# Attention with the sums, the widening, the weighing and the output of a tile one turn later, and the statistics of two layers joined in the next stage

## Chip, core and metric

One core of a Trainium2 chip runs the whole program. The metric is the device time of one execution in microseconds (us). The profile calls the engines PE (matrix products), ACT (activations, one operand stream), DVE (vector work), POOL (vector work and gathers) and SP (which only issues transfers here).

## What is computed

Four pairs of a cross-attention-like layer and a feed-forward layer, each with a layer norm in front and a gate behind, run over x of 32 x 128 tokens with 128 features. Layers 1, 2 and 3 (l1x, l2x, l3x) attend from each sequence of 128 tokens to its 77 context tokens with 16 heads of 8 features. The lines that matter for the change:

```python
def _layernorm(x, axis=-1, eps=1e-05):
    m = jnp.mean(x, axis=axis, keepdims=True)
    v = jnp.var(x, axis=axis, keepdims=True)
    return (x - m) / jnp.sqrt(v + eps)
...
    attn = jnp.einsum('bhtd,bhsd->bhts', qh, kh) * scale
    attn = jax.nn.softmax(attn, axis=-1)
    ctx = jnp.einsum('bhts,bhsd->bhtd', attn, vh)
    ctx = ctx.transpose(0, 2, 1, 3).reshape(bsz, t, H * D)
    out = ctx @ out_w.T + out_b
...
    x = x + jnp.tanh(g_xattn[1]) * _L1_xattn_ref(_layernorm(x, axis=-1), ctx_1024, ctx_1024, ...)
    x = x + jnp.tanh(g_ffn[1]) * _L1_ffn_ref(_layernorm(x, axis=-1), ...)
    x = x + jnp.tanh(g_xattn[2]) * _L2_xattn_ref(_layernorm(x, axis=-1), ctx_1024, ...)
    x = x + jnp.tanh(g_ffn[2]) * _L2_ffn_ref(_layernorm(x, axis=-1), ...)
    x = x + jnp.tanh(g_xattn[3]) * _L3_xattn_ref(_layernorm(x, axis=-1), ctx_1024, ctx_1024, mask, ...)
```

## The kernel before

The program is a row of stages with a barrier of all engines between two of them: concat_linear, quantised_ffn, attention l1x, route_scores and experts (l1f), combine_project and attention l2x, sine_ffn (l2f), attention l3x, token_choice (l3f). x stays in on-chip memory throughout, as 32 tiles of 128 tokens, one per sequence. Each engine runs its own list of instructions in the written order, and semaphores hold an instruction until what it needs is done.

The function `attention` writes each engine's list by a loop over turns k. One tile passes through these steps, each a small function in the code:

- PE: score (L608, in l3x after the mask products L602) into the four score banks of PSUM, of which there is one set; AHEAD = 2 tiles ahead of the turn.
- DVE: row maximum (L720), subtraction (L725) into one of four buffers of weights. This empties the score banks.
- ACT: exponent (L673) in place.
- POOL: two folds (L554, L555, L559) that add the 77 columns into fewer; DVE: `total` (L741) adds the rest, `invert` (L747) takes the reciprocal.
- PE: `turn` (L621) transposes the weights; ACT: `keep_turned` (L681) copies them out of PSUM.
- ACT: `widen` (L687) spreads the reciprocals; PE: `turn_share` (L626) transposes them.
- PE: `weigh` (L643) multiplies weights and values; ACT: `keep_heads` (L694) copies the heads and the shares out of PSUM together; POOL: `heads` (L565) multiplies the two.
- PE: `output` (L651), ACT: `keep_out` (L700), POOL: `add` (L578) adds the result to x; in l1x and l3x `add_bias` (L571) adds the bias.
- DVE: `spread` (L753, `bn_stats`) and `joined` (L757, `bn_aggr`) make the mean and variance of the new tile for the layer norm of the next stage.

Before, PE's turn k is weigh(k-1), output(k-2), turn_share(k-1), turn(k), score(k+2); ACT's is widen(k-1), keep_heads(k-1), keep_out(k-2), keep_turned(k), exponent(k+1); POOL's is folds of k, heads(k-1), bias(k), add(k-2); DVE's is maximum and subtraction of k+1, spread(k-3), total(k), joined(k-3), invert(k). The loop has 34 turns (35 on DVE). After the last exponent ACT takes a square root of one column (L714), so that the table of square roots is loaded for the next stage.

Weights pass four buffers, everything else two. `weigh` of a tile writes the PSUM range that `keep_heads` of the tile before reads, and its bank is shared with the output; it also waits until the output two tiles back has been copied.

Keys and values come by SP: `load_keys` (L469) issues 16 transfers and `load_values` (L477) 6, for a group of four tiles, two groups being held. For the third group (j = 2) and later, the keys wait until all tiles of the group two before are scored, the values until those are weighed. SP's list is keys(2), values(2), keys(3), values(3), and so on, to group 7.

The class `Norm` serves the layer norms of other stages: `stats(c)` makes the statistics of a chunk of tiles (4, 4, 8, 8, 8), `root` (ACT, L127) and `scales` (DVE, L132 and L137) turn them into factor and shift, `centre` (L150) applies them, `turn` (L159) transposes, `keep` (L164) copies. With `ready=True` the statistics come from the attention stage in front; `stats` does nothing then, and `root` waits for nothing.

Of the kernel before, what the change touches and what calls it, by code (L numbers as in the profile page):

```python
# [21 lines left out]
P = 128  # L22
# [58 lines left out]
class Norm:  # L81
# [5 lines left out]
    def __init__(self, nc, ctx, t, stage, s, dst, who, bank=0, ring=True, banks=2, chunks=CHUNKS, like=None, ready=False, rows=None):  # L87
        self.t, self.dst, self.who, self.bank, self.ring, self.banks = t, dst, who, bank, ring, banks
        self.at = [slice(sum(chunks[:c]), sum(chunks[:c + 1])) for c in range(len(chunks))]
        self.ready = ready  # L90
        self.stat, self.var_ready, self.rooted, self.recip, self.scaled = (
            s.one("stat"), s.one("var_ready"), s.one("rooted"), s.one("recip"), s.one("scaled"))
        self.normed = {e: s.one(f"normed_{e}") for e in sorted(set(who))}
        self.turned, self.kept = s.one("turned"), s.one("kept")
        self.rows, self.ranked = rows, s.one("ranked")
        if like is not None:
            self.st, self.mv, self.rstd, self.shift = like.st, like.mv, like.rstd, like.shift
            return
        if ready:
            self.mv = t["mv"]  # L100
        else:
            self.st = ctx.enter_context(nc.sbuf_tensor(stage + "_st", [P, NT, 6], F32))
            self.mv = ctx.enter_context(nc.sbuf_tensor(stage + "_mv", [P, NT, 2], F32))
        self.rstd = ctx.enter_context(nc.sbuf_tensor(stage + "_rstd", [P, NT], F32))
        self.shift = ctx.enter_context(nc.sbuf_tensor(stage + "_shift", [P, NT], F32))
# [10 lines left out]
    def tiles(self, v, first, last):  # L116
        for n in range(first, last):
            v.bn_stats(self.st[:, n, :], self.t["x"][:, n * P:(n + 1) * P]).then_inc(self.stat, 1)
        for n in range(first, last):
            v.wait_ge(self.stat, n + 1)  # L120
            v.bn_aggr(self.mv[:, n, :], self.st[:, n, :]).then_inc(self.var_ready, 1)
# [358 lines left out]
def attention(nc, t, d, layer, gate_at, bias_v=False, bias_out=False, masked=False, router=None):  # L480
# [14 lines left out]
    with ExitStack() as ctx:  # L495
# [12 lines left out]
        stat, var_ready, st = s.one("stat"), s.one("var_ready"), ctx.enter_context(nc.sbuf_tensor(layer + "_st", [P, 2, 6], F32))  # L508
# [40 lines left out]
        def _(pool):  # L549
# [30 lines left out]
            for k in range(NT + 2):  # L580
                if k < NT:
                    fold_once(k)
                    fold_again(k)
                if 1 <= k <= NT:
                    heads(k - 1)
                if bias_out and k < NT:
                    add_bias(k)
                if k >= 2:
                    add(k - 2)

        @block.tensor
        def _(pe):
# [64 lines left out]
            for k in range(NT + 2):  # L657
                if 1 <= k <= NT:
                    weigh(k - 1)
                if k >= 2:  # L660
                    output(k - 2)
                if 1 <= k <= NT:
                    turn_share(k - 1)
# [6 lines left out]
        def _(sc):  # L670
# [32 lines left out]
            for k in range(NT + 2):  # L703
                if 1 <= k <= NT:
                    widen(k - 1)
                    keep_heads(k - 1)
                if k >= 2:
                    keep_out(k - 2)
# [8 lines left out]
        def _(v):  # L717
# [31 lines left out]
            def spread(n):  # L749
                v.wait_ge(residual, n + 1)  # L750
                if n >= 2:
                    v.wait_ge(var_ready, n - 1)
                v.bn_stats(st[:, n % 2, :], t["x"][:, n * P:(n + 1) * P]).then_inc(stat, 1)  # L753

            def joined(n):
                v.wait_ge(stat, n + 1)
                v.bn_aggr(t["mv"][:, n, :], st[:, n % 2, :]).then_inc(var_ready, 1)  # L757
# [407 lines left out]
def route_scores(nc, t, d, stage, E, norm):  # L1165


    with ExitStack() as ctx:
        s = Sems(nc, ctx, stage + "r")
        rows = t["own_rows"]  # L1170
        ln = Norm(nc, ctx, t, stage + "r", s, lambda n: rows[:, n, 0:D], ("pool", "pool", "pool", "dve") if norm else ("pool", "pool", "dve", "act"), ring=False, ready=True)
# [100 lines left out]
        def _(v):  # L1272
# [1291 lines left out]
def sine_ffn(nc, t, d, stage, gate_at, w_later):  # L2564
# [270 lines left out]
def build(nc, d, out, stages=range(8)):  # L2835
    with ExitStack() as ctx:
# [33 lines left out]
        sb("mv", [P, NT, 2])  # L2870
        sb("wstat", [P, 512])
# [78 lines left out]
        with ExitStack() as held:  # L2950
# [79 lines left out]
```

## Time and profile before

| what | value |
|---|---|
| time, median of 3 runs | 1423.46 us (1414.45 to 1430.36) |
| profiled execution | 1428.93 us, span 1427.2 |
| granted TensorE clock, mean | 0.886 of full speed |
| busy in the span | PE 76%, DVE 62%, POOL 57%, ACT 54% |
| turns of l1x, of l2x, of l3x begin and end | 217 to 345, 712 to 842, 957 to 1091 us |
| l1f / l2f begin | 354 us / 852 us |

The span is the profiled time from the first to the last instruction; the execution's own time is 1.7 us longer. A row of the timeline has the start, the time of the group, engine, line, operation, tile written and tile read, count, and in brackets the idle time of the engine before it with what ended it. A row of groups has the count, the busy time and mean of one, and the idle time before such instructions. "SPq" is SP's transfer queue, whose rows are issues. The shares of the span are averages over stages that differ; the stretches tell more.

### The profile page before, as it was taken

How to read it: one execution, taken by the hardware profiler on the slowest of the kernel's cores; microseconds unless marked ns; L12 is line 12 of the kernel's file. 1: busy time of each engine (PE TensorE's matmuls, PEld its weight loads, DVE VectorE, ACT ScalarE, POOL GpSimd, SP SyncE). 2: the span in 40 equal slices, each digit the busy share in tenths (PEclk: the TensorE clock that was granted, in tenths of full speed). 3: DMA queues.
4: the chain of work that ended last, by engine and by line, in shares of the span. 5: the costliest groups of instructions: out<-in, count | busy, mean ns of one | idle time of the engine just before them, and what ended most of it. 6: DMA issues, size and time to landing. Idle time of an engine off the chain costs nothing. (4 is left out here: it accounts for less than half of the span.)

```text
span 1427.2 us, 26251 instructions
## 1 busy us (share of the span) xinstructions
PE 1091.1 (76%) x8905; PEld 791.4 (55%) x8905; DVE 882.0 (62%) x2041; ACT 775.9 (54%) x1518; POOL 810.9 (57%) x1187
## 2 busy tenths in 40 slices
PE   5682497987449998544589878879997883999995
PEld 5331375665438888334466654647775552556563
DVE  6789968997541110433499968969997685434331
ACT  3378457887634544223578877747887541322221
POOL 5200136887335552755067768837887554588875
PEclk9696699999669999756789988989999895999998
DMA  3000000110137886221001111000110311355552
GB/s 115 8 0 0 8 12 13 20 20 13 50 100 213 248 224 180 56 48 42 6 13 20 21 25 18 1 3 14 21 20 19 140 45 41 77 102 111 104 94 22
DMA packets 98101, 81.63 MB, mean 57 GB/s; under 512 B 54585, under 2 KB 77122, under 8 KB 97714
## 3 DMA queue, kind: packets, MB, share of 16 engines
q1 hardware_dynamic: 82386, 62.19, 15.6%
q0 software_dynamic: 15584, 17.78, 7.4%
q8 instruction: 72, 1.18, 0.4%
q14 instruction: 59, 0.48, 0.1%
HBM read 56.69 MB, written 15.66 MB: 51 GB/s over the span
## 5 line engine op out<-in xcount | busy, mean ns | idle before, releaser
L1735 PE MATMUL ps<-topk_up_sb,topk_wu 128*128 128x512 f32 x256 | 120.5, 607 | 10.4 <-issue 10.4
L1530 POOL DMA_INDIRECT out<-topk_shared,l3f_route_slots x64 | 100.8, 1576 | 19.9 <-issue 16.0
L2244 ACT ACTIVATE l1f_g_h<-ps,l1f_g_wd 128x256 f32<-128x256 f32 (+1 forms) x156 | 62.7, 455 | 76.4 <-PE ps L2208 33.8
L1885 DVE TENSOR_TENSOR sb_xnT<-topk_ga,ps 128x512 f32<-128x512 f32 x64 | 44.1, 688 | 95.8 <-ACT topk_ga L1619 86.0
L2275 DVE TENSOR_TENSOR l1f_g_y<-ps,l1f_g_wd 128x256 f32<-128x256 f32 (+1 forms) x39 | 15.6, 401 | 138.2 <-PE ps L2217 119.4
L1619 ACT ACTIVATE topk_ga<-ps 128x512 f32<-128x512 f32 x64 | 38.6, 603 | 110.5 <-PE ps L1735 71.8
L2208 PE MATMUL ps<-l1f_g_xgT,l1f_g_wu 128*128 128x256 f32 (+1 forms) x312 | 73.7, 382 | 12.2 <-issue 9.9
L554 POOL TENSOR_TENSOR l2x_half<-l2x_prob 128x608 f32<-128x608 f32 x32 | 40.9, 1278 | 69.3 <-ACT l2x_prob L673 69.3
L2152 POOL DMA_INDIRECT l1f_g_xg<-l1f_rows,l1f_route_slots x71 | 68.1, 959 | 15.5 <-issue 10.5
L1735 PEld LDWEIGHTS ps<-topk_up_sb,topk_wu 128*128 128x128 f32 x256 | 45.6, 193 | 54.5 <-issue 52.7
L1526 POOL DMA_INDIRECT topk_xg<-l3f_rows,l3f_route_slots x64 | 64.3, 1005 | 19.7 <-issue 19.1
L2217 PE MATMUL ps<-l1f_g_wd,l1f_g_h 128*128 128x128 f32 x568 | 69.7, 275 | 0.0
L2338 POOL DMA_INDIRECT l2x_c_yg<-l1f_y_rows,sb_dest x64 | 61.3, 958 | 14.7 <-issue 13.3
L2208 PEld LDWEIGHTS ps<-l1f_g_xgT,l1f_g_wu 128*128 128x128 f32 x312 | 55.9, 200 | 20.2 <-issue 11.2
L2217 PEld LDWEIGHTS ps<-l1f_g_wd,l1f_g_h 128*128 128x128 f32 x568 | 66.7, 192 | 0.6
L608 PE MATMUL ps<-sb_kblk,sb_xnT 32*128 32x308 f32 x512 | 53.3, 486 | 16.3 <-DVE l2x_prob L725 11.2
L1747 PEld LDWEIGHTS ps<-topk_wd,sb_xnT 128*128 128x128 f32 x512 | 59.0, 192 | 9.4 <-DVE sb_xnT L1885 9.4
L554 POOL TENSOR_TENSOR l3x_half<-l3x_prob 128x608 f32<-128x608 f32 x32 | 40.8, 1274 | 40.5 <-ACT l3x_prob L673 40.5
L1747 PE MATMUL ps<-topk_wd,sb_xnT 128*128 128x128 f32 x512 | 60.0, 275 | 1.4 <-DVE sb_xnT L1885 1.4
L554 POOL TENSOR_TENSOR l1x_half<-l1x_prob 128x608 f32<-128x608 f32 x32 | 40.9, 1277 | 28.0 <-ACT l1x_prob L673 28.0
L720 DVE TENSOR_REDUCE l3x_rowmax<-ps 128x12 f32<-128x924 f32 x64 | 48.2, 795 | 13.8 <-PE ps L608 13.8
L997 POOL MEMSET sb_l0f_up<- 128x1232 f32 (+1 forms) x4 | 4.8, 1252 | 89.2 <-DVE sb_xc L907 89.2
(526 smaller groups left out, 3419.7 us busy)
## 6 DMA issues: line engine op xcount, KB each, us to landing
l1f_g_wd<-l1f_W SPq DMA_DIRECT2D x39, 322.0 KB
l1f_g_wu<-l1f_W SPq DMA_DIRECT2D x39, 256.0 KB
topk_wu<-l3f_W SPq DMA_DIRECT2D x16, 512.0 KB
l1f_y_rows<-l1f_g_y SPq DMA_DIRECT2D x32, 128.0 KB
topk_wd<-l3f_W SPq DMA_DIRECT2D x16, 256.0 KB
l3f_rows<-l3f_route_own_rows SPq DMA_DIRECT2D x1, 2304.0 KB
sb_x<-x SPq DMA_DIRECT2D x8, 256.0 KB, 6.8
sb_l0f_up<-sb_l0f_up SPq DMA_DIRECT2D x128, 9.6 KB
```

Source lines behind the costliest of these rows:

```text
L554: pool.tensor_tensor(half[n % 2][:, :, 1:F1 + 1], prob[n % 4][:, :, 0:F1], prob[n % 4][:, :, F1:2 * F1], ALU.add).then_inc(folded_once, 1)
L608: ins = pe.matmul(ps[:, 2 + g, 0:GK], t["xnT"][rows, n * P:(n + 1) * P], kblk[j % 2][rows, n % MV, :, :].rearrange("p h k -> p (h k)"), st ...
L720: v.tensor_reduce(by_group(rowmax[n % 2])[:, part, :], scores[:, part, :, :], X, ALU.max).then_inc(done, 1)
L1526: pool.indirect_dma_start(out=xg[g % R][:, i, :], out_offset=None, in_=u["rows"], in_offset=spot(g, i)).then_inc(row_came[g % R], 16)
L1530: pool.indirect_dma_start(out=out_rows, out_offset=spot(g, i), in_=y[g % 2][:, i, :], in_offset=None, compute_op=ALU.add).then_inc(y_added ...
L1735: ins = pe.matmul(ps[:, 2 * (c % 2) + i, :], wu[g % W][:, (i * CX + c) * P:(i * CX + c + 1) * P], xgT[g % 2][:], start=True, stop=True)
L1747: ins = pe.matmul(ps[:, 4 + g % 2, i * P:(i + 1) * P], xh[g % 2][:, c, i * P:(i + 1) * P], wd[g % W][:, c * P:(c + 1) * P], start=(c == 0) ...
L2152: pool.indirect_dma_start(out=xg[r][:, i, :], out_offset=None, in_=u["rows"], in_offset=bass.IndirectOffsetOnAxis(ap=u["slots"][:, at + i: ...
L2208: pe.matmul(ps[:, c, 0:rows(g)], wu[g % W][:, c * P:(c + 1) * P], xgT[g % 2][:, 0:rows(g)], start=True, stop=True).then_inc(made, 1)
L2217: ins = pe.matmul(ps[:, 4 + g % 2, i * P:(i + 1) * P], h[g % 2][:, c, i * P:(i + 1) * P], wd[g % W][:, c * P:(c + 1) * P], start=(c == 0), ...
L2244: sc.activation(h[g % 2][:, c, 0:rows(g)], ps[:, c, 0:rows(g)], ACT.Gelu, bias=wd[g % W][:, C * P + c:C * P + c + 1]).then_inc(acted, 1)
L2338: pool.indirect_dma_start(out=yg[n % R][:, c, :], out_offset=None, in_=t["y_rows"], in_offset=bass.IndirectOffsetOnAxis(ap=t["dest"][:, c ...
```

## The change

In `attention`, `weigh`, `turn_share`, `widen`, `keep_heads` and `heads` go from tile k-1 to tile k-2 of the turn, `output`, `keep_out` and `add` from k-2 to k-3, `total` and `invert` from k to k-1, `spread` from k-3 to k-4. Scores, maximum, subtraction, exponent, folds, transposes of the weights and their copies stay. The loops are one turn longer. `bn_stats` now writes one buffer that lives for the whole program (`st`, 32 x 6 numbers per partition), so it need not wait for `joined` of two tiles before.

`joined` stays in l3x alone (`join=True`). For l1x and l2x the 32 `bn_aggr` go to the next stage: `Norm` gets a switch `spread`, with which `stats` issues the `bn_aggr` without the `bn_stats`, and `root` waits for them. In l1f they are placed by hand among the work on the router's vectors; in l2f the calls of `stats` that did nothing before now issue them.

```diff
-        self.ready = ready
+        self.ready, self.spread = ready, spread
...
-        if ready:
-            self.mv = t["mv"]
+        if ready or spread:
+            self.st, self.mv = t["st"], t["mv"]
...
     def tiles(self, v, first, last):
+        if not self.spread:
+            for n in range(first, last):
+                v.bn_stats(self.st[:, n, :], self.t["x"][:, n * P:(n + 1) * P]).then_inc(self.stat, 1)
         for n in range(first, last):
-            v.bn_stats(self.st[:, n, :], self.t["x"][:, n * P:(n + 1) * P]).then_inc(self.stat, 1)
-        for n in range(first, last):
-            v.wait_ge(self.stat, n + 1)
+            if not self.spread:
+                v.wait_ge(self.stat, n + 1)
             v.bn_aggr(self.mv[:, n, :], self.st[:, n, :]).then_inc(self.var_ready, 1)
...
-            for k in range(NT + 2):
-                if 1 <= k <= NT:
-                    weigh(k - 1)
-                if k >= 2:
-                    output(k - 2)
-                if 1 <= k <= NT:
-                    turn_share(k - 1)
+            for k in range(NT + 3):
+                if 2 <= k <= NT + 1:
+                    weigh(k - 2)
+                if k >= 3:
+                    output(k - 3)
+                if 2 <= k <= NT + 1:
+                    turn_share(k - 2)
                 if k < NT:
                     turn(k)
                 if k + AHEAD < NT:
...
             def spread(n):
                 v.wait_ge(residual, n + 1)
-                if n >= 2:
-                    v.wait_ge(var_ready, n - 1)
-                v.bn_stats(st[:, n % 2, :], t["x"][:, n * P:(n + 1) * P]).then_inc(stat, 1)
+                v.bn_stats(t["st"][:, n, :], t["x"][:, n * P:(n + 1) * P]).then_inc(stat, 1)
...
-            for k in range(NT + 3):
+            for k in range(NT + 4):
                 if k + 1 < NT:
                     raw_weights(k + 1)
-                if k >= 3:
-                    spread(k - 3)
-                if k < NT:
-                    total(k)
-                if k >= 3:
-                    joined(k - 3)
-                if k < NT:
-                    invert(k)
+                if k >= 4:
+                    spread(k - 4)
+                if 1 <= k <= NT:
+                    total(k - 1)
+                if join and k >= 4:
+                    joined(k - 4)
+                if 1 <= k <= NT:
+                    invert(k - 1)
...
             if norm:
+                ln.stats(v, 0)
                 step(v.tensor_tensor(vsq[:], vec[:], vec[:], ALU.mult))
                 v.tensor_reduce(vn[:], vsq[:], X, ALU.add).then_inc(sq_ready, 1)
+                ln.stats(v, 1)
                 ln.scales(v, 0)
...
                 ln.centre(v, "dve", 1)
+                ln.stats(v, 2)
                 v.wait_ge(both_made, 1)
                 v.tensor_copy(w[:, 256:256 + E], ps[:, 7, 0:E]).then_inc(both_kept, 1)
+                ln.stats(v, 3)
+                ln.stats(v, 4)
                 step(v.reciprocal(temp[:, 1:2], temp[:, 0:1]))
...
-        norm = Norm(nc, ctx, t, stage, s, two_blocks(t["stage"]), ("pool", "pool", "pool", "act"), bank=5, banks=1, ready=True)
+        norm = Norm(nc, ctx, t, stage, s, two_blocks(t["stage"]), ("pool", "pool", "pool", "act"), bank=5, banks=1, spread=True)
...
-                attention(nc, u, d, "l3x", 3, bias_out=True, masked=True)
+                attention(nc, u, d, "l3x", 3, bias_out=True, masked=True, join=True)
```

ACT's and POOL's loops change in the same way. The lines of the program move by 2 to 5 with the change: PE's L608, L621, L626, L643, L651 of before are L610, L623, L628, L645, L653 after.

The end of l1x on PE, before. The number behind a name is the buffer: `pt1` and `wide1` are tile 31's turned weights and widened reciprocals, `oT0` the product of tile 30, `oT1` that of tile 31 in the last row.

```order
L626 MATMUL ps<-sb_ident,l1x_wide0 128x128
L621 MATMUL ps<-sb_ident,l1x_prob3 103x128 x8
L621 MATMUL ps<-sb_ident,l1x_prob3 102x128 x4
L643 MATMUL ps<-l1x_pt1,sb_l0f_up 32x128 x12
L651 MATMUL ps<-sb_wstat,l1x_oT0 128x128
L626 MATMUL ps<-sb_ident,l1x_wide1 128x128
L651 MATMUL ps<-sb_wstat,l1x_oT1 128x128
```

And after:

```order
L623 MATMUL ps<-sb_ident,l1x_prob3 103x128 x8
L623 MATMUL ps<-sb_ident,l1x_prob3 102x128 x4
L645 MATMUL ps<-l1x_pt0,sb_l0f_up 32x128 x12
L653 MATMUL ps<-sb_wstat,l1x_oT1 128x128
L628 MATMUL ps<-sb_ident,l1x_wide0 128x128
L645 MATMUL ps<-l1x_pt1,sb_l0f_up 32x128 x12
L653 MATMUL ps<-sb_wstat,l1x_oT0 128x128
L628 MATMUL ps<-sb_ident,l1x_wide1 128x128
```

The transposes of tile 31 (`prob3`, 12 of them) were followed by one weighing; now two weighings follow them, each with an output and a sharing behind it.

The start of l2f on DVE, before, from the last of the phase constants (`turns0`): reciprocals and shifts of three chunks of the norm (`rstd`, `shift`), and then the sine layer's own loop.

```order
L2758 TENSOR_TENSOR l2f_sb_turns0<-l2f_sb_turns0,l2f_sb_whole0 128x8
L132 RECIPROCAL l2f_rstd<-l2f_rstd 128x8
L137 SCALAR_TENSOR_TENSOR l2f_shift<-sb_mv,l2f_rstd 128x8
L132 RECIPROCAL l2f_rstd<-l2f_rstd 128x8
L137 SCALAR_TENSOR_TENSOR l2f_shift<-sb_mv,l2f_rstd 128x8
L132 RECIPROCAL l2f_rstd<-l2f_rstd 128x8
L137 SCALAR_TENSOR_TENSOR l2f_shift<-sb_mv,l2f_rstd 128x8
L2771 TENSOR_SCALAR l2f_sb_sn0<-l2f_sb_ga0 128x512
```

And after:

```order
L2763 TENSOR_TENSOR l2f_sb_turns0<-l2f_sb_turns0,l2f_sb_whole0 128x8
L123 BN_AGGR sb_mv<-sb_st 128x2 x8
L134 RECIPROCAL l2f_rstd<-l2f_rstd 128x8
L139 SCALAR_TENSOR_TENSOR l2f_shift<-sb_mv,l2f_rstd 128x8
L123 BN_AGGR sb_mv<-sb_st 128x2 x8
L134 RECIPROCAL l2f_rstd<-l2f_rstd 128x8
L139 SCALAR_TENSOR_TENSOR l2f_shift<-sb_mv,l2f_rstd 128x8
L123 BN_AGGR sb_mv<-sb_st 128x2 x8
L134 RECIPROCAL l2f_rstd<-l2f_rstd 128x8
L139 SCALAR_TENSOR_TENSOR l2f_shift<-sb_mv,l2f_rstd 128x8
L2776 TENSOR_SCALAR l2f_sb_sn0<-l2f_sb_ga0 128x512
```

In front of each pair of a reciprocal and a shift stand eight `bn_aggr` now, which ACT's root of that chunk waits for.

The start of l1f on DVE, before, from the copy of the router's turned vectors to the second set of scales:

```order
L1294 COPY l1f_route_vecT<-ps 128x8
L150 TENSOR_SCALAR l1f_route_own_rows<-sb_x,l1fr_rstd,l1fr_shift 128x128
L1297 COPY sb_wstat<-ps 128x8
L1298 RECIPROCAL sb_route_temp<-sb_route_temp 128x1
L132 RECIPROCAL l1fr_rstd<-l1fr_rstd 128x8
L137 SCALAR_TENSOR_TENSOR l1fr_shift<-sb_mv,l1fr_rstd 128x8
```

And after:

```order
L1296 COPY l1f_route_vecT<-ps 128x8
L152 TENSOR_SCALAR l1f_route_own_rows<-sb_x,l1fr_rstd,l1fr_shift 128x128
L123 BN_AGGR sb_mv<-sb_st 128x2 x8
L1300 COPY sb_wstat<-ps 128x8
L123 BN_AGGR sb_mv<-sb_st 128x2 x16
L1303 RECIPROCAL sb_route_temp<-sb_route_temp 128x1
L134 RECIPROCAL l1fr_rstd<-l1fr_rstd 128x8
L139 SCALAR_TENSOR_TENSOR l1fr_shift<-sb_mv,l1fr_rstd 128x8
```

Twenty-four `bn_aggr` came in, eight in front of the copy into `sb_wstat` and sixteen behind it.

## Rows read from the trace of the kernel before

**Rows 1.** Busy time by stretch (start:end, length, then PE, PEld, DVE, ACT, POOL, clock)

```profile
216.70:345.00 128.30, 113.03 (x1462) 83.34 (x1460) 121.02 (x248) 106.75 (x215) 106.03 (x183) 0.97 0.11 19
...
957.00:1091.00 134.00, 130.30 (x1582) 92.06 (x1582) 121.27 (x246) 106.78 (x215) 105.61 (x182) 0.97 0.10 17
```

**Rows 2.** Timeline of PE in l1x, three starts of the score

```profile
311.75 0.80 PE L608 MATMUL ps<-sb_l0f_up,sb_xnT 32*128 32x308 f32 x8 [1.12 <-DMA sb_l0f_up<-sb_l0f_up]
...
315.59 0.80 PE L608 MATMUL ps<-sb_l0f_up,sb_xnT 32*128 32x308 f32 x8 [0.38 <-DVE l1x_prob L725]
...
328.63 0.80 PE L608 MATMUL ps<-sb_l0f_up,sb_xnT 32*128 32x308 f32 x8 [1.66 <-DMA sb_l0f_up<-sb_l0f_up]
```

**Rows 3.** What PE waited for in l2x

```profile
PE ps L608 <- DMA sb_kblk<-l2x_kT: 3.1, 2, 1.8
```

**Rows 4.** Timeline of SP's queue in l1x

```profile
230.13 12.14 SPq L469 DMA_DIRECT2D sb_l0f_up<-sb_l0f_up  x16
242.32 5.17 SPq L477 DMA_DIRECT2D sb_l0f_up<-sb_l0f_up  x6
...
327.39 5.50 SPq L477 DMA_DIRECT2D sb_l0f_up<-sb_l0f_up  x6
```

**Rows 5.** Groups of instructions of DVE in l1x

```profile
L741 DVE TENSOR_REDUCE l1x_rowsum<-l1x_half 128x16 f32<-128x320 f32 x31 | 15.0, 483 | 1.9 <-POOL l1x_half L559 0.2
...
L757 DVE BATCH_NORM_AGGREGATE sb_mv<-l1x_st 128x2 f32<-128x6 f32 x28 | 4.8, 172 | 0.0
```

**Rows 6.** Timeline of a turn in l1x, PE and ACT

```profile
300.01 0.89 PE L643 MATMUL ps<-l1x_pt,sb_l0f_up 103*32 103x128 f32 x24
...
300.82 0.34 ACT L687 ACTIVATE l1x_wide<-l1x_rden 128x128 f32<-128x128 f32 x1
...
300.83 0.49 PE L651 MATMUL ps<-sb_wstat,l1x_oT 128*128 128x128 f32 x2
...
301.21 0.33 PE L626 MATMUL ps<-sb_ident,l1x_wide 128*128 128x128 f32 x1
...
304.71 0.34 ACT L687 ACTIVATE l1x_wide<-l1x_rden 128x128 f32<-128x128 f32 x1
```

**Rows 7.** Timeline of the end of l1x, ACT and PE

```profile
348.55 1.28 ACT L714 ACT_TABLE_LOAD   x1
...
349.85 0.20 ACT L714 ACTIVATE sb_root_first<-sb_eps_ln 128x1 f32<-128x1 f32 x1
...
350.30 0.33 PE L626 MATMUL ps<-sb_ident,l1x_wide 128*128 128x128 f32 x1 [0.84 <-ACT l1x_wide L687]
350.71 0.38 ACT L694 ACTIVATE l1x_both<-ps 128x256 f32<-128x256 f32 x1 [0.47 <-issue]
351.00 0.36 ACT L700 ACTIVATE l1x_gated<-ps,sb_gate 128x128 f32<-128x128 f32 x1
```

**Rows 8.** Timeline of DVE in the first stage: a batch of eight joined, scaled, the next

```profile
13.74 0.62 DVE L121 BATCH_NORM_AGGREGATE l0x_mv<-l0x_st 128x2 f32<-128x6 f32 x8
14.73 0.20 DVE L132 RECIPROCAL l0x_rstd<-l0x_rstd 128x8 f32<-128x8 f32 x1 [0.37 <-ACT l0x_rstd L127]
...
15.06 1.64 DVE L118 BATCH_NORM_STATS2 l0x_st<-sb_x 128x6 f32<-128x128 f32 x8
```

**Rows 9.** Timeline of the start of l2f, ACT and DVE

```profile
856.72 1.28 ACT L2690 ACT_TABLE_LOAD   x1
...
858.41 0.20 DVE L132 RECIPROCAL l2f_rstd<-l2f_rstd 128x8 f32<-128x8 f32 x1
...
858.65 0.67 ACT L2667 ACTIVATE l2f_sb_ga<-ps,sb_phase 128x512 f32<-128x512 f32 x1
```

**Rows 10.** Groups of POOL in l2f, its product

```profile
L2723 POOL TENSOR_TENSOR l2f_sb_sn<-l2f_sb_ga,l2f_sb_sn 128x512 f32<-128x512 f32 x31 | 41.6, 1342 | 10.3 <-DVE l2f_sb_sn L2771 10.3
```

**Rows 11.** Timeline of the start of l1f, DVE and ACT

```profile
358.48 0.17 DVE L1297 COPY sb_wstat<-ps 128x8 f32<-128x8 f32 x1 [1.42 <-PE ps L1226]
...
362.67 0.58 ACT L164 ACTIVATE sb_xnT<-ps 128x512 f32<-128x512 f32 x1
```

More of the change, by code:

```diff
@@ L85, with __init__ @@
     CHUNKS = (4, 4, 8, 8, 8)
-    def __init__(self, nc, ctx, t, stage, s, dst, who, bank=0, ring=True, banks=2, chunks=CHUNKS, like=None, ready=False, rows=None):
+    def __init__(self, nc, ctx, t, stage, s, dst, who, bank=0, ring=True, banks=2, chunks=CHUNKS, like=None, ready=False, rows=None, spread=False):
         self.t, self.dst, self.who, self.bank, self.ring, self.banks = t, dst, who, bank, ring, banks
         self.at = [slice(sum(chunks[:c]), sum(chunks[:c + 1])) for c in range(len(chunks))]
-        self.ready = ready
+        self.ready, self.spread = ready, spread
         self.stat, self.var_ready, self.rooted, self.recip, self.scaled = (
@@ L477, in load_values, with attention @@
         sp.dma_start(t["vpad"][j % 2][row:row + many, c, :, 32 * i:32 * i + 32], src[:, :, 32 * i:32 * i + 32]).then_inc(came, 16)
-def attention(nc, t, d, layer, gate_at, bias_v=False, bias_out=False, masked=False, router=None):
+def attention(nc, t, d, layer, gate_at, bias_v=False, bias_out=False, masked=False, router=None, join=False):
     AHEAD = 2
@@ L507, in attention @@
         root_warm, router_here = s.one("root_warm"), s.one("router_here")
-        stat, var_ready, st = s.one("stat"), s.one("var_ready"), ctx.enter_context(nc.sbuf_tensor(layer + "_st", [P, 2, 6], F32))
+        stat, var_ready = s.one("stat"), s.one("var_ready")
         ps, w = t["ps"], t["wstat"]
@@ L583, in _ @@
                     fold_again(k)
-                if 1 <= k <= NT:
-                    heads(k - 1)
+                if 2 <= k <= NT + 1:
+                    heads(k - 2)
                 if bias_out and k < NT:
                     add_bias(k)
-                if k >= 2:
-                    add(k - 2)
+                if k >= 3:
+                    add(k - 3)
         @block.tensor
@@ L656, in _ @@
                 score(n)
-            for k in range(NT + 2):
-                if 1 <= k <= NT:
-                    weigh(k - 1)
-                if k >= 2:
-                    output(k - 2)
-                if 1 <= k <= NT:
-                    turn_share(k - 1)
+            for k in range(NT + 3):
+                if 2 <= k <= NT + 1:
+                    weigh(k - 2)
+                if k >= 3:
+                    output(k - 3)
+                if 2 <= k <= NT + 1:
+                    turn_share(k - 2)
                 if k < NT:
@@ L702, in _ @@
             exponent(0)
[L703 to L708, printed above, removed]
+            for k in range(NT + 3):
+                if 2 <= k <= NT + 1:
+                    widen(k - 2)
+                    keep_heads(k - 2)
+                if k >= 3:
+                    keep_out(k - 3)
                 if k < NT:
@@ L750, in spread @@
                 v.wait_ge(residual, n + 1)
-                if n >= 2:
-                    v.wait_ge(var_ready, n - 1)
-                v.bn_stats(st[:, n % 2, :], t["x"][:, n * P:(n + 1) * P]).then_inc(stat, 1)
+                v.bn_stats(t["st"][:, n, :], t["x"][:, n * P:(n + 1) * P]).then_inc(stat, 1)
             def joined(n):
                 v.wait_ge(stat, n + 1)
-                v.bn_aggr(t["mv"][:, n, :], st[:, n % 2, :]).then_inc(var_ready, 1)
+                v.bn_aggr(t["mv"][:, n, :], t["st"][:, n, :]).then_inc(var_ready, 1)
             raw_weights(0)
@@ L1170, in route_scores @@
         rows = t["own_rows"]
-        ln = Norm(nc, ctx, t, stage + "r", s, lambda n: rows[:, n, 0:D], ("pool", "pool", "pool", "dve") if norm else ("pool", "pool", "dve", "act"), ring=False, ready=True)
+        ln = Norm(nc, ctx, t, stage + "r", s, lambda n: rows[:, n, 0:D], ("pool", "pool", "pool", "dve") if norm else ("pool", "pool", "dve", "act"), ring=False, ready=not norm, spread=norm)
         shared_here = s.one("shared_here")
@@ L2870, in build @@
         sb("mv", [P, NT, 2])
+        sb("st", [P, NT, 6])
         sb("wstat", [P, 512])
```

## The prediction

> **What bounds the kernel now.** I read the busy time by stretch first [rows 1]. In the first attention layer, l1x, the busiest engine is DVE, 121.0 of 128.3 us; l2x is built alike. In l3x, which adds mask matmuls, it is PE, 130.3 of 134.0. That says who is busy, not what ends last, so the starts of one instruction come next. The score matmuls of a tile (PE, L608) come 3.84 us apart (311.75 to 315.59), and what they wait for is DVE's subtraction L725, which empties the only score banks [rows 2]. So a turn of l1x and l2x holds a closed ring: score, row maximum, subtraction, next score. In the same rows two starts wait for something else: 1.12 and 1.66 us on a DMA, and l2x has two such waits of 3.1 us together [rows 3]. SP's queue shows why: 16 key and 6 value issues per four tiles, the keys of group 2 take 12.14 us from 230.13, its values 5.17 from 242.32, and so on without a gap to the last values at 327.39; from the first of these values to the last, five groups later, is 85.07 us, 17.0 per four tiles, where four turns of 3.84 need 15.4 [rows 4]. SP is thus the slower of the two, it begins when the score of tile 3 is done, and the score of tile 28 can't start before it has issued the last keys. Up to tile 28, l1x and l2x end when SP lets them; l3x ends when PE does.
>
> The Trainium skill's page "Perfetto Trace Analysis" (Identifying the Most-Contended Engine) would have the engine of the highest occupancy optimised first, which is DVE here; its section What "DMA-bound" means names the other case, an issuing sequencer whose track is solid with DMA slices. The trace agrees with the second, by the two DMA waits; what the first would give is the second rival below.
>
> **The change in the steady turn.** DVE's `total` (L741) and `invert`, ACT's widening and the copies behind it, PE's weighing and output, and POOL's product and sum all move one turn back, together. A turn of slack comes in at two places: between the weighing and the copies that it reads (L681), and between POOL's folds and the row sums. DVE's row sums had waited 0.2 us for POOL in the whole of l1x [rows 5]: nothing to recover. ACT's turn is 3.89 us (widening at 300.82 and 304.71), and between widening and the copy of the heads lie PE's L651 and L626 [rows 6]; these three stay neighbours in the new order, so ACT's stall there stays. The ring of [rows 2] and PE's list in l3x keep all their instructions. 28 `bn_aggr` of 172 ns leave DVE in the stretch shown of l1x [rows 5], and as many in l2x's, 4.8 us each: this frees DVE time in a ring that DVE does not set alone, ahead of a tile that SP sets. I take the steady turns at 0, between 0 and the gain of the second rival.
>
> **SP's first values.** The values of group 2 wait until tile 3 is weighed, now a turn later, behind the score of tile 6. Its end by the rows: 230.13 (score of tile 3 done) + 3 x 3.84 = 241.65, + 0.89 for weighing [rows 6] = 242.54, against 242.32 when SP gets there [rows 4]. All later issues shift by 0.2; I take 0.3 in each of l1x and l2x (0 to 1.1, the size of the smaller DMA wait), 0 in l3x, which has no DMA wait to lengthen.
>
> **The end of each layer.** Here every instruction waits for the one before. Before, the last sharing, turned at 350.30, has its tile's weighing already behind it. In the new order that slot is tile 30's, and tile 31 is weighed only when the bank is free, after the copy of an output that ends at 351.00 + 0.36 = 351.36 [rows 7]. From there weighing to output is 0.82 (300.01 to 300.83), output to sharing 0.38 (to 301.21) [rows 6], and sharing to the copy of the heads 0.41 (350.30 to 350.71) [rows 7]: 351.42 + 0.82 + 0.38 + 0.41 = 353.03 where 350.71 stood, +2.3 us. Behind it the same chain runs as before. l1x and l2x no longer end with a `bn_aggr` (0.17 us [rows 5]): +2.1 each; l3x +2.3. Bounds per layer: 1.6 (0.82 + 0.38 + 0.41 alone, if the wait for the copy were hidden) and 3.9 (a whole turn). All three ends look alike. Sum +6.5.
>
> **Where the statistics land.** A batch of eight `bn_aggr` takes 0.62 us (13.74), much less than eight alone, as the first stage shows; the reciprocal behind the root follows 0.99 after its start, and the next batch can start 1.32 after it (15.06) [rows 8]. In l2f (the sine stage) ACT now has to wait for the three batches of eight, which DVE issues only behind its phase constants, each behind the scales of the one before. DVE comes there at 858.41, where it ran the reciprocals before [rows 9]. A root ends some 0.93 after its batch's start, so the third at 858.41 + 2 x 1.32 + 0.93 = 861.98. Behind the roots ACT loads the sine table, 1.28 us at 856.72 in before, hidden under DVE's constants; now it ends at 863.3, and the first angle goes from 858.65 to about 863.4: +4.8 us. POOL, which carries the stage (32 products), then waited 10.3 us over the next 31 of them for DVE [rows 10]; some of that can be caught up, I take 0.8: +4.0. Bounds: 2.5, if a quarter or so of the 10.3 us closes up, and 5.5, if the two early batches of four (0.36 each) come on top in full. What has covered the table load before are those constants; that cover is gone.
>
> The Trainium skill's page "ScalarE: Activation LUTs" (What ACT_TABLE_LOAD costs) counts some 1.38 us of drain beside each load of 1.28. By that the first angle would be 1.4 us later still, and the sum 13.2; the trace has the load's 1.28 us and none behind it: at the end of l1x a load starts at 348.55 and ACT's next instruction at 349.85 [rows 7].
>
> In l1f two batches of four stand in the first microsecond (partly beside ACT and loads), one of eight before L1297 at 358.48, where DVE had idled 1.42 us [rows 11], and sixteen (about 1.25) behind it. The second set of scales comes some 1.6 us later; ACT paces the stage from there, and the copy of the third block, 362.67 [rows 11], waits about 1.1 longer. Of this I take 0.7: bounds 0.3 (all but the first batch beside other work) and 2.5 (1.6 and both early batches).
>
> **The sum.** 6.5 + 0.6 + 4.0 + 0.7 = +11.8 us on the profiled execution of 1428.93 (span 1427.2), which is 5.5 above the median of the three runs, 1423.46. None of the steps depends on which execution: 1423.5 + 11.8 = 1435.3, or +0.83%. About 1% (14.2 us here) is what a measurement tells from no change. By all lower bounds (4.8, 0, 2.5, 0.3) it would be 7.6, by all upper ones 21.9; three of the four rest on chains with every link in the rows, so I expect 9 to 15 and 1432 to 1439 as the likeliest case's own range.
>
> **Rivals.** *The stage heads take no harm.* If POOL's and ACT's queues in l2f and l1f catch up all of the new waits, only ends and SP count: 6.5 + 0.6 = 7.1, 1430.6. For it: POOL's waits of 10.3 us; against it: they are a third of a microsecond per step, a latency rather than slack. *Turns shorten (not slower).* If DVE's occupancy is what sets the turn, the removed `bn_aggr` give back 2 x 4.8, and l3x could lose up to PE's idle 134.0 - 130.3 = 3.7 by the added slack: 11.8 - 13.3 = -1.5, 1422. It decides from the point where the score of tile 28 starts without a DMA wait; against it stand both waits of [rows 2] and PE's 97% in l3x. The Trainium skill's rule on occupancy, cited above, would be this case. *The heads carry everything.* If l2f takes 5.5 and l1f 2.5, the sum is 6.5 + 0.6 + 8.0 = 15.1, 1438.6, over 1%. It decides when neither POOL in l2f nor ACT in l1f gains on its predecessor after the late start; for it, that the engines behind wait for each other step by step. *The change doesn't do what it says* isn't likely: the order on DVE and PE shows every move.
>
> **Chances.** The forecast 0.45, heads free 0.22, turns shorter 0.13, heads carried in full 0.2. A measurement scatters by some us (the three runs span 16). Of the forecast about a third lies over 1% with that, of the full carry over a half, of free heads a tenth: with a little for what I have not seen, slower 0.3, faster 0.05, same 0.65. For 8 in 10 the range goes from the shorter turns, 1422, to 1446, which holds the full carry with an end of three or four microseconds more.
>
> **What would show it.** Right: the starts of L608 still 3.84 apart and the two DMA waits still there; ends of l1x, l2x, l3x with a second round of weighing, output and sharing behind the table load, 2.3 us longer; three `bn_aggr` batches behind the phase constants and ACT's table load at about 862; SP's first values in l1x waiting for PE. Wrong: exponents of l1x closer together than before, a DMA wait gone, or a table load of l2f still near 856.7.

## The result and the profile after

The changed kernel takes 1438.05 us (median of 10 runs, 1434.55 to 1445.82), the kernel before in the same session 1419.47 (10 runs, 1414.45 to 1430.36). The ratio is 1.0126 with a 95% interval of 1.0093 to 1.0158: 18 us slower, 13 to 22. A second session gave 1.0119 (1.0080 to 1.0159). The forecast was +11.8 us or +0.83%: the change is slower, as forecast, but by more, as 11.8 lies below the interval. The ratio is above the 1% that the prediction took as the least that a measurement tells from no change; the lower end of the interval (0.93%) is not.

The two profiled executions say nothing of the kind at first sight: 1428.93 us before, 1427.04 after, which is below all ten timed runs of the changed kernel. So the reading has to go by stages. Stages begin where engines leave the barrier; these are the first instructions after it in the timeline of the changed kernel, for l1x, l1f, l2x, l2f, l3x, l3f:

```profile
216.29 1.28 ACT L675 ACT_TABLE_LOAD   x1 [1.58 <-PEq L66]
357.82 0.38 DVE L123 BATCH_NORM_AGGREGATE sb_mv<-sb_st 128x2 f32<-128x6 f32 x4 [0.95 <-PEq L66]
701.86 1.28 ACT L675 ACT_TABLE_LOAD   x1 [1.13 <-PEq L66]
843.98 0.64 DVE L123 BATCH_NORM_AGGREGATE sb_mv<-sb_st 128x2 f32<-128x6 f32 x8 [0.95 <-PEq L66]
952.00 1.28 ACT L675 ACT_TABLE_LOAD   x1 [3.56 <-PEq L66]
1098.46 0.48 ACT L129 ACTIVATE l3fr_rstd<-sb_mv,sb_eps_ln 128x4 f32<-128x4 f32 x2 [2.29 <-PEq L66]
```

In the kernel before the same places are 216.32, 354.58, 712.26, 852.13, 956.93 and 1101.16. The lengths (us):

| stage | before | after | difference |
|---|---|---|---|
| l1x | 138.26 | 141.53 | +3.3 |
| l1f, experts, combining | 357.68 | 344.04 | -13.6 |
| l2x | 139.87 | 142.12 | +2.3 |
| l2f | 104.80 | 108.02 | +3.2 |
| l3x | 144.23 | 146.46 | +2.2 |
| l3f | 326.04 | 326.84 | +0.8 |

The second row hides the result. In the 14 profiles taken for this document its length goes from 343.0 to 357.7 us with the old order and from 344.0 to 355.9 with the new; the same stage of the kernel before with one unused buffer took 348.67. Its first 20 us, the router's scores, hold all that the change touches: their last instruction (L1318, L1323 in the changed kernel) starts 20.54 us into the stage before (at 375.12) and 21.13 after (at 378.95), +0.6. The rest is gathers and weights that no step of the change moves. So the change is read from the other stages, and from the timed runs.

**Turns.** The starts of the scores (PE, L610, was L608) in l1x, to compare with [rows 2]:

```profile
311.59 0.80 PE L610 MATMUL ps<-sb_l0f_up,sb_xnT 32*128 32x308 f32 x8 [1.46 <-DMA sb_l0f_up<-sb_l0f_up]
315.43 0.80 PE L610 MATMUL ps<-sb_l0f_up,sb_xnT 32*128 32x308 f32 x8 [0.38 <-DVE l1x_prob L727]
...
328.48 0.80 PE L610 MATMUL ps<-sb_l0f_up,sb_xnT 32*128 32x308 f32 x8 [1.56 <-DMA sb_l0f_up<-sb_l0f_up]
```

Again 3.84 us from one to the next, and both DMA waits are there. SP's queue, to compare with [rows 4]:

```profile
229.79 12.14 SPq L471 DMA_DIRECT2D sb_l0f_up<-sb_l0f_up  x16
242.14 5.17 SPq L479 DMA_DIRECT2D sb_l0f_up<-sb_l0f_up  x6
```

From keys to values are 12.35 us where 12.19 were. DVE is busy for 118.1 us of the stretch of [rows 1] instead of 121.0, and from the first exponent of l1x to the last are 123.7 us (123.9 before), of l2x 124.7 (125.3), of l3x 129.1 (129.4). The work that DVE lost bought next to nothing.

**Ends.** The end of l1x, to compare with [rows 7]; the last row is the busy time by stretch (PE, PEld, DVE, ACT, POOL, then the granted clock):

```profile
348.39 1.28 ACT L716 ACT_TABLE_LOAD   x1
...
350.14 0.33 PE L628 MATMUL ps<-sb_ident,l1x_wide 128*128 128x128 f32 x1 [1.26 <-ACT l1x_wide L689]
350.56 0.38 ACT L696 ACTIVATE l1x_both<-ps 128x256 f32<-128x256 f32 x1 [0.47 <-issue]
...
351.30 1.52 PE L645 MATMUL ps<-l1x_pt,sb_l0f_up 103*32 103x128 f32 x24 [0.83 <-ACT l1x_both L696]
...
352.74 0.80 PE L653 MATMUL ps<-sb_wstat,l1x_oT 128*128 128x128 f32 x2
353.33 0.42 PE L628 MATMUL ps<-sb_ident,l1x_wide 128*128 128x128 f32 x1
353.84 0.38 ACT L696 ACTIVATE l1x_both<-ps 128x256 f32<-128x256 f32 x1 [2.44 <-PE ps L645]
```

```profile
351.22:356.82 5.60, 3.25 (x29) 2.20 (x29) 0.83 (x3) 1.19 (x4) 1.99 (x5) 0.50 0.00 0
```

The second round of weighing, output and sharing is where the prediction put it: the copy of the heads runs at 350.56, and again at 353.84, 3.28 later, not 2.3. The weighing that took 0.89 us in the steady turn takes 1.52, the output 0.80 instead of 0.49: the granted clock of this stretch is 0.50, half the full speed (1.2 GHz), after PE had waited 1.26 us for the widening behind the load and 0.83 us more for the copy of the heads. Stretches of the same length at the ends of l2x and l3x have 0.60 and 0.74. From the last exponent's start to the next stage are 13.5, 13.0 and 12.9 us in l1x, l2x, l3x, where 10.1, 10.1 and 10.4 stood: +3.4, +2.9, +2.6. In l3x the last weighing still ran at full speed (0.89, at 1092.50), the last output no longer (0.80 instead of 0.49).

**l2f.** Here ACT and DVE at the start, to compare with [rows 9]:

```profile
852.89 0.64 DVE L123 BATCH_NORM_AGGREGATE sb_mv<-sb_st 128x2 f32<-128x6 f32 x8
853.56 0.30 ACT L129 ACTIVATE l2f_rstd<-sb_mv,sb_eps_ln 128x8 f32<-128x8 f32 x1 [1.02 <-DVE sb_mv L123]
853.88 1.28 ACT L2695 ACT_TABLE_LOAD   x1
...
855.17 0.21 ACT L2695 ACTIVATE l2f_sb_sc<-l2f_sb_turns 128x8 f32<-128x8 f32 x1
855.29 1.25 ACT L2672 ACTIVATE l2f_sb_ga<-ps,sb_phase 128x512 f32<-128x512 f32 x2
...
856.57 1.54 POOL L2728 TENSOR_TENSOR l2f_sb_sn<-l2f_sb_ga,l2f_sb_sn 128x512 f32<-128x512 f32 x1 [7.75 <-DVE l2f_sb_sn L2776]
```

The third batch's root ends at 853.86, 9.9 us into the stage, the load follows it, the first angle comes at 11.3 where it came at 6.5: +4.8, to the tenth what was worked out. (The Trainium skill, "ScalarE: Activation LUTs", What ACT_TABLE_LOAD costs, adds a drain of 1.38 us to a load; here the load ends at 855.16 and ACT's next instruction runs at 855.17.) But POOL catches up nothing of it. Its last product, first before, then after:

```profile
930.03 1.27 POOL L2723 TENSOR_TENSOR l2f_sb_sn<-l2f_sb_ga,l2f_sb_sn 128x512 f32<-128x512 f32 x1 [0.36 <-DVE l2f_sb_sn L2771]
926.78 1.28 POOL L2728 TENSOR_TENSOR l2f_sb_sn<-l2f_sb_ga,l2f_sb_sn 128x512 f32<-128x512 f32 x1 [0.36 <-DVE l2f_sb_sn L2776]
```

That is 77.9 and 82.8 us into the stage. In the five profiles with the new statistics it is 82.8 to 82.9, in those without them or with them joined early 77.8 to 78.3. The stage's length is less clear, as behind that product come 25 to 29 us that differ from profile to profile, mostly with PE's clock: here 26.9 before, at a granted clock of 0.89, and 25.2 after, at 1.00, so that of the 4.9 only 3.2 are seen. Over all profiles the stage takes 108.0 to 109.8 with the new statistics (mean 108.4) and 103.0 to 106.0 where they are finished before it (mean 104.3).

### The profile page after: what moved, and what is told of

Same layout as the page of the kernel before. It is cut to its first block and busy times, and to the rows that moved or that the text cites. A ratio compares the mean times of both kernels' runs of the same rounds, so it can differ in the third digit from the quotient of the medians.

```text
span 1425.3 us, 26161 instructions
## 1 busy us (share of the span) xinstructions
PE 1083.0 (76%) x8905; PEld 782.4 (55%) x8905; DVE 883.1 (62%) x2041; ACT 776.0 (54%) x1518; POOL 810.8 (57%) x1187
## 5 line engine op out<-in xcount | busy, mean ns | idle before, releaser
L2280 DVE TENSOR_TENSOR l1f_g_y<-ps,l1f_g_wd 128x256 f32<-128x256 f32 (+1 forms) x39 | 15.6, 401 | 134.5 <-PE ps L2222 106.9
L2213 PE MATMUL ps<-l1f_g_xgT,l1f_g_wu 128*128 128x256 f32 (+1 forms) x312 | 70.4, 369 | 10.4 <-ACT l1f_g_xgT L2241 5.6
L2157 POOL DMA_INDIRECT l1f_g_xg<-l1f_rows,l1f_route_slots x71 | 68.1, 959 | 15.5 <-issue 10.4
L2343 POOL DMA_INDIRECT l2x_c_yg<-l1f_y_rows,sb_dest x64 | 61.1, 954 | 14.7 <-issue 13.6
L610 PE MATMUL ps<-sb_kblk,sb_xnT 32*128 32x308 f32 x512 | 53.7, 490 | 15.2 <-DVE l2x_prob L727 9.3
L722 DVE TENSOR_REDUCE l1x_rowmax<-ps 128x12 f32<-128x924 f32 x64 | 48.2, 795 | 13.8 <-PE ps L610 13.5
```

Source lines behind the costliest of these rows:

```text
L610: ins = pe.matmul(ps[:, 2 + g, 0:GK], t["xnT"][rows, n * P:(n + 1) * P], kblk[j % 2][rows, n % MV, :, :].rearrange("p h k -> p (h k)"), st ...
L722: v.tensor_reduce(by_group(rowmax[n % 2])[:, part, :], scores[:, part, :, :], X, ALU.max).then_inc(done, 1)
L2157: pool.indirect_dma_start(out=xg[r][:, i, :], out_offset=None, in_=u["rows"], in_offset=bass.IndirectOffsetOnAxis(ap=u["slots"][:, at + i: ...
L2213: pe.matmul(ps[:, c, 0:rows(g)], wu[g % W][:, c * P:(c + 1) * P], xgT[g % 2][:, 0:rows(g)], start=True, stop=True).then_inc(made, 1)
L2343: pool.indirect_dma_start(out=yg[n % R][:, c, :], out_offset=None, in_=t["y_rows"], in_offset=bass.IndirectOffsetOnAxis(ap=t["dest"][:, c ...
```

## The experiments

Theory A: the time lies in the serial ends and in l2f's and l1f's first steps. Theory B: the new buffer moves other tiles, and transfers get slower. Theory C: turns are longer outside the profile. The measured 18 us are above what the stages of the trace add up to (about 13), which B or C would explain.

**The turn order alone** (e1_turn).

```diff
-def attention(..., router=None, join=False):
+def attention(..., router=None, join=True):
...
-ready=not norm, spread=norm)
+ready=True)
...
-bank=5, banks=1, spread=True)
+bank=5, banks=1, ready=True)
```

> Only the turn order of the change: sums, widening, weighing and output a turn later in all three attention layers, but the 32 bn_aggr of each layer stay in the attention (as before), and the next stages read finished statistics. Theory A (the time lies in the serial ends, as the trace of the changed kernel shows: l1x 3.3 us longer, l2x and l3x 2.2 each): +7 to +8 us over before, ends with two rounds of weighing, l2f's table load again near its old place. Theory B (the new buffer moves other tiles, and the transfers of the expert and combining stages get slower by some 6 us): +13. Theory C (turns themselves are longer than in the profiled execution): +13 or more, with exponents further apart.

Measured 1434.98 us, ratio 1.0090 (1.0058 to 1.0122), 13 us (8 to 17). By the trace: from the last exponent to the next stage 13.6, 13.7 and 12.9 us, 9.6 together above the kernel before; l2f's first angle back at 6.55; exponents 123.9, 124.4, 129.1 us from first to last. The timed figure alone is B's or C's, 13, and A's 7 to 8 lies just below the interval. The exponents speak against C, in a profiled execution that was itself the longest of its kernel (1440.06 us); B is left to the run with the buffer. A's places are right, with longer ends than it expected.

**The statistics alone** (e2_stats): the turn loops of before, the rest of the change.

> Only the statistics of the change: turn order of before, bn_stats into the long-lived buffer, bn_aggr of l1x and l2x in the next stages. Theory A: l1f +0.6, l2f +3.2, less 0.2 at each of two ends: +3.5 us over before. Theory B: +9 to +10. Theory C: +3.5.

Measured 1429.40 us, ratio 1.0043 (1.0011 to 1.0074), 6 us (2 to 11); B's 9 to 10 lies in that too. The first angle of l2f comes at 11.4, POOL's last product at 82.9; the ends take 9.9, 9.9 and 10.4 us. By the trace A gives 4.9 + 0.6 - 0.4 = 5.1.

**The buffer alone** (e3_buffer).

```diff
         sb("mv", [P, NT, 2])
+        sb("st", [P, NT, 6])
```

> The kernel before with the buffer of 32 x 6 numbers allocated at the place where the change has it, and never used; no instruction differs. Theories A and C: no difference (within 0.3%). Theory B: +6 us.

Measured 1421.36 us, ratio 0.9992 (0.9959 to 1.0026), where B's 6 us would be 1.0042. B falls.

**The changed kernel again** (e4_after).

> The changed kernel once more, in the same session as its parts. Theory A: +12 us over before, the sum of the two parts within 3 us; what is above that is scatter of the expert and combining stages. Theories B and C: +18 again.

Measured 1436.72 us, ratio 1.0119, 17 us (11 to 23): nearer to the 18 of B and C, with A's 12 inside the interval. The parts, 0.90% and 0.43%, add up to 1.33%; with the width of each interval (0.3%) that is one number. The trace's stages are those of the first profile to 0.3 us in l1x, l2x, l2f and l3x.

**Statistics of l2f ahead of the phase constants** (e5_early).

```diff
-            constants_before()
             for c in range(2, NCH):
                 norm.stats(v, c)
+            constants_before()
+            for c in range(2, NCH):
                 norm.scales(v, c)
```

> The changed kernel, but in l2f DVE joins all 32 tiles' statistics before its phase constants, in the time in which it waits for a transfer; only the scales of the last three chunks stay behind the constants. Theory A (l2f is longer because three rounds of join, root and scales stand in front of ACT's sine table load): l2f falls from 108.0 us to 103 to 104, the table load is back under the constants, the whole 4 to 5 us below the changed kernel. Rival (l2f is longer because of the batches' own DVE time, 24 x 78 ns = 1.9 us, or the turn order before it): l2f stays above 106.

Measured 1437.78 us, ratio 1.0078 (1.0045 to 1.0110): 0.4 to 0.5% under the changed kernel's two ratios, whose intervals overlap with this one. DVE and ACT of l2f, which began at 853.06 here:

```profile
854.39 1.68 DVE L123 BATCH_NORM_AGGREGATE sb_mv<-sb_st 128x2 f32<-128x6 f32 x24
...
858.06 1.28 ACT L2695 ACT_TABLE_LOAD   x1
...
859.77 0.69 ACT L2672 ACTIVATE l2f_sb_ga<-ps,sb_phase 128x512 f32<-128x512 f32 x1
```

Twenty-four joins take 1.68 us while DVE waits for a transfer anyway, the load is under the constants again, and the first angle is at 6.7, POOL's last product at 78.3. So it is the place of the joins, not their own time. The stage's length, 106.9, missed the expected 103 to 104 and is on the rival's side of 106; what decides against the rival is the first angle and the last product, and that the same edit gave 104.9 in e9. The 28.5 us behind the product hold weight products of 5.44 us where another kernel's take 3.81, with a granted clock of 0.69 in that stretch.

**No values by SP** (e6_before_novalues, e7_after_novalues).

```diff
-                sp.wait_ge(heads_made, MV * (j - 1))
-                load_values(sp, t, t["vall"], j, v_here[j % 2])
```

> The kernel before without the transfers of the values of groups 2 to 7 in all three attention layers; the weighing uses the values that are there. SP has 11.7 us of issues per four tiles left. Theory A (SP sets tile 28 in l1x and l2x): both DMA waits of the scores go, l1x and l2x are each some 3 us shorter (l1x about 135, l2x about 137), l3x the same (144). Rival (DVE's occupancy sets the turn, DMA waits only take up slack): l1x and l2x shorten by less than 1 us.

> The same omission in the changed kernel. Theory A: the turn order gives nothing in the steady turns with SP out of the way either; first to last exponent within 1 us of the kernel before with the same omission, and l1x longer by 3 to 4 us, l2x by 2 to 2.5. Rival (the change shortens the turns, hidden under SP): first to last exponent of l1x 3 to 5 us shorter than in the kernel before with the omission.

Both leave out transfers that the result needs, so only their turns are read. First to last exponent: before 121.6, 121.9, 129.3 us, after 121.6, 121.5, 129.1. What PE waited for in the turns of l1x without values, first of the kernel before, then of the changed one:

```profile
PE ps L606 <- DVE l1x_prob L721: 12.9, 31, 3.0
```

```profile
PE ps L608 <- DVE l1x_prob L723: 6.9, 13, 3.0
PE ps L626 <- ACT l1x_wide L685: 4.9, 16, 0.9
```

No DMA is left in either. SP's list cost l1x 2.4 and l2x 3.4 us, less in l1x than the 3 expected. With SP out of the way the two orders have the same turn to within 0.4 us in a layer: what the change frees in DVE is no gain waiting behind SP. Part of PE's wait only changes its place, from the subtraction to the widening. The lengths of the stages missed: l1x is 1.5 us longer than in e6 where 3 to 4 were expected (its end takes 2.4 more, but the first exponent of e6 came 0.9 later in the stage), l2x 3.0 where 2 to 2.5 were. The Trainium skill's rule to optimise the engine of the highest occupancy first ("Perfetto Trace Analysis", Identifying the Most-Contended Engine) would have paid here had DVE set the turn; the trace and these two runs speak against it.

**The table load at the very end** (e8_lateload), on the kernel before.

```diff
-                if k + 1 == NT:
+                if k == NT + 1:
                     sc.activation(t["root_first"][:], t["eps_ln"][:], ACT.Sqrt).then_inc(root_warm, 1)
```

> The kernel before with ACT's load of the square root table (the one-column root behind the last exponent) moved behind the last copy of an output, in all three layers. Theory A (the end of a layer is a serial chain through ACT): each layer 0.8 to 1.3 us shorter, PE's clock in the end higher or the same; about 3 us in all, which the timed runs can hardly tell from nothing. Rival (the load is hidden beside other work at the end): no layer shorter by more than 0.3 us.

Measured 1423.63 us, ratio 0.9996 (0.9966 to 1.0026). Each end is 0.5 us shorter (9.6, 9.6, 9.9): between the two expectations. One row of ACT at the end of l1x says why:

```profile
350.30 0.31 ACT L687 ACTIVATE l1x_wide<-l1x_rden 128x128 f32<-128x128 f32 x1 [0.52 <-DVE l1x_rden L747]
```

Without the load the widening waits for DVE's reciprocals; the load had covered that.

**Both mended** (e9_mended): the changed kernel with e5's and e8's edits.

> The changed kernel with l2f's statistics joined ahead of the phase constants, and with ACT's load of the square root table behind the last copy of an output. Theory A (the ends cost what they do by a longer serial chain and by PE's lower clock behind the load): with the load gone PE waits less before the last sharings and keeps its full clock longer; each end 1.4 to 2.4 us shorter than in the changed kernel (last exponent to the next stage 11 to 12 us, where the changed kernel has 12.9 to 13.5 and the one before 10.1 to 10.4). Rival (PE's clock falls with the serial chain itself): 0.5 to 1.4 us shorter, the last weighings still at half the clock. Total 6 to 10 us over the kernel before.

Measured 1427.30 us, ratio 1.0038 (1.0000 to 1.0076), 5 us (0 to 11) where 6 to 10 were expected. The ends take 11.5, 11.3 and 11.5 us, 1.4 to 2.0 less than in the changed kernel, and the last weighing runs in 0.89 to 0.90 us in all three, so the rival (0.5 to 1.4, at half the clock) falls. Against e8's ends, where the load stands in the same place, 1.6 to 1.9 us a layer are left for the added round.

**PE kept busy at the end** (e11_busy): the changed kernel and twelve transposes more.

```diff
+                if k == NT:
+                    pe.wait_ge(turned_kept, PIECES * NT)
+                    busy(8)
                 if 2 <= k <= NT + 1:
                     turn_share(k - 2)
+                if k == NT:
+                    busy(4)
```

> The changed kernel with twelve transposes more on PE at the end of each layer, whose results nobody reads: eight in front of the sharing of tile 30, where PE waits for ACT's table load, four behind it. Theory A (PE's clock falls in its wait for the load, and that makes the last weighing, output and sharing slow): weighing of tile 31 back at 0.9 us, the end of each layer 0.5 to 1.0 us shorter than in the changed kernel in spite of the added work. Rival (the clock falls by the light load of the whole end): weighing and output stay slow, or the fall comes a few instructions later and the end gains less than 0.3 us.

The end of l1x, and its stretch as in the changed kernel:

```profile
351.81 0.38 ACT L705 ACTIVATE l1x_both<-ps 128x256 f32<-128x256 f32 x1 [0.47 <-issue]
...
352.55 0.90 PE L649 MATMUL ps<-l1x_pt,sb_l0f_up 103*32 103x128 f32 x24 [0.39 <-ACT l1x_both L705]
353.37 0.49 PE L657 MATMUL ps<-sb_wstat,l1x_oT 128*128 128x128 f32 x2
353.70 0.27 PE L632 MATMUL ps<-sb_ident,l1x_wide 128*128 128x128 f32 x1
354.06 0.38 ACT L705 ACTIVATE l1x_both<-ps 128x256 f32<-128x256 f32 x1 [1.41 <-PE ps L649]
```

```profile
351.12:356.72 5.60, 2.68 (x34) 1.89 (x34) 1.08 (x4) 2.06 (x8) 2.19 (x5) 1.00 0.00 0
```

The clock stays at 1.00 and the round costs 2.25 us (351.81 to 354.06), as the prediction had it. It is 1.00 in the same stretches of l2x and l3x too. The ends take 12.1, 12.1 and 12.6 us, 1.4, 0.9 and 0.3 less than without the added work; the 0.3 of l3x, where only the last output had been slow, is below A's 0.5 to 1.0. Against the kernel before the three ends cost 6.3 us, where the prediction had 6.5. That is theory A: PE's clock had fallen in its waits, and work put into them keeps it up. By the rival, a clock that falls with the light load of the whole end, weighing and output would have stayed slow. The Trainium skill says that the matmul engine scales its power with its use, so that matmuls should run back to back ("Perfetto Trace Analysis", Matmul Optimizations); the two stretches, 0.50 and 1.00, agree. (The one timed run, 1439.7 us, tells nothing at this size.)

**A third buffer of keys** (e10_threekeys), on the kernel before.

```diff
+            sp.wait_ge(cleared, 1)
+            load_keys(sp, t, t["kT"], 2, k_here[2], kblk[2])
             for j in range(2, NT // MV):
-                sp.wait_ge(scored, MV * (j - 1))
-                load_keys(sp, t, t["kT"], j, k_here[j % 2])
+                if j + 1 < NT // MV:
+                    sp.wait_ge(scored, MV * (j - 1))
+                    load_keys(sp, t, t["kT"], j + 1, k_here[(j + 1) % 3], kblk[(j + 1) % 3])
```

> The kernel before with a third buffer of keys in the attention layers, filled at the start of the stage while SP is idle; nothing else moves. Theory A (SP's list sets tile 28 in l1x and l2x): SP is one group ahead, both DMA waits of the scores go, first to last exponent 121.6 us in l1x (123.5 to 123.9 before) and 121.9 in l2x (125.1 to 125.4), l3x unchanged: 6 us, 0.4% faster than before, a version ahead of both kernels. Rival (transfers of keys into the stage's start delay other engines): no gain in the exponents.

Measured 1414.51 us, ratio 0.9972 (0.9939 to 1.0004): by the timed runs alone unclear. By the trace clear: exponents 121.5 and 121.8 us from first to last, l3x 129.4, l1x 135.8 us long, l2x 136.4. SP starts one group ahead, behind POOL's clearing of the new buffer, where it had been idle until 230.13:

```profile
217.21 12.14 SPq L469 DMA_DIRECT2D l1x_kblk<-sb_l0f_up  x16
229.52 11.87 SPq L469 DMA_DIRECT2D sb_l0f_up<-sb_l0f_up  x16
```

**Both gains on the kernel before** (e12_best).

> The third buffer of keys and the table load behind the last copy of an output, both on the kernel before. Theory A (both gains lie at different places of the chain, the SP list up to tile 28 and the end of each layer): 5.7 + 1.4 = 7 us, 0.5% faster than before; l1x 135.4, l2x 135.9, l3x some 0.4 shorter. Rival (the third buffer's gain in the timed runs is the scatter of the other stages): within 0.3% of before, with l1x and l2x no shorter than before.

Measured 1408.76 us, ratio 0.9891 (0.9833 to 0.9949): faster than the kernel before, and so than the changed one. By the trace l1x takes 136.3 and l2x 135.9 us, first to last exponent 121.6 and 121.8; l3x's end is shorter by 0.5, its length (144.7) is not. These stages account for about 6 us; the timed runs show 15 (7 to 24), so that scatter of other stages may be in it: the second row of the table above was the shortest of all in this profile (343.0).

## Why the prediction was right where it was, and what it missed

*Turns at 0.* Held: 3.84 us, both DMA waits, and no difference with SP out of the way either (e6, e7). *SP's 0.3 per layer.* The list did shift, by 0.16 us in l1x, but exponents don't show it.

*The ends, +6.5.* The mechanism held: one more round of weighing, output and sharing, +2.3 by its links, and with PE at full clock it costs 2.25, the three ends together 6.3 (e11). (The working starts the weighing at 351.42 without saying why, 0.06 behind the row's 351.36.) The size failed at the clock: the links came from the steady turn, where PE runs at full speed, and were put into a stretch in which it waits. Together the ends cost 8.9 us, at half the clock in l1x and in part of l2x and l3x; by e11 some 2.6 of them are the clock's.

*l2f, +4.0.* The +4.8 at the first angle was exact, and e5 shows its cause. The step that failed is that POOL would catch up 0.8 of it: its last product is 4.9 later. By the mean of the profiles the stage is 4.1 longer, close to the forecast by luck: the 0.8 come in the part behind that product, which goes with PE's clock, and no run shows that the change has a part in it. POOL's waits of 10.3 us [rows 10] come one per step and follow the chain; they are no slack. *l1f, +0.7.* Measured 0.6.

*The sum.* 8.9 + 4.9 + 0.6 less some tenths in the turns (1.2 by the exponents of this pair) is about 13 us by the trace, or 0.9%, where 11.8 stood; the timed runs say 18 (13 to 22), and 17 (11 to 23) in the second session. The two missed terms add 2.4 and 0.9; the turns and SP's 0.6, which doesn't show, take most of it back. So the trace explains little more than 1 us of the 6 by which the timed result is above the forecast, and by the trace alone it would not be over 1%, to which 0.3 had been given. That 1438.05 us lies in the 1432 to 1439 of the likeliest case is partly luck: the kernel before took 1419.47 in ten runs, 4 us less than the 1423.46 of three runs to which the 11.8 were added. The rival in which the heads carry everything has almost the measured time (1438.6), by luck too: it is right in l2f (4.9, where it has 5.5), not in l1f (0.6, where it has 2.5), and it leaves the ends at 6.5. The rivals with shorter turns and free heads fell. The 4 to 5 us between 13 and the timed figures are no more than the intervals allow; if they are real, their place stays open. The buffer is not it (e3). Two parts that hold nothing of the change are longer on average in the seven profiles with the new order, the combining (135.9 us, where the old order has 133.5) and what follows the first 16 us of l3f (313.3, 311.3), but within one order they scatter by 6 to 11 us, so that neither is shown to be it.

## What to carry to other kernels

A turn of slack costs a round of the serial end, once per loop and not per turn: it pays only if some engine waits in the steady turn for what is moved, and the row with that wait has to be shown first. Durations for such an end should not be taken from the busy part without a look at PE's clock there. And work that is moved to the next stage lands on its start, where a batch in front of a wait that is there anyway is nearly free (the first angle at 6.7 us instead of 6.5), and the same batch behind it costs its whole chain (11.3).

## Not expected of the hardware

PE's granted clock was 0.50 in the end of l1x, after waits of 1.26 and 0.83 us for ACT behind a busy stage, and twelve transposes of no use kept it at 1.00; the end got shorter by 0.3 to 1.4 us with more work in it. Eight `bn_aggr` in a batch took 0.64 us and sixteen 1.16 in l1f, 24 took 1.68 in l2f, about 70 to 80 ns each, where one alone took 172 ns. The stage with the gathers scattered by 15 us over the 14 profiles, in parts that the change doesn't touch, which is about as much as the whole change; the changed kernel itself, profiled twice, took 344.0 and 349.6 us there.
